# Graph layer with routed attention: value bias loaded early, first scores inside the key products, norm shifts added where the turned rows are evicted, second norm's gain and shift folded into W1

### Which function is being tuned?

```python
normed = _ln(hs, g1, b1)                       # norm with gain and shift
scores = sigmoid(normed @ Wr + br)
_, idx = top_k(-scores, 188)                   # the routed rows
q, kk, v = normed @ Wq + bq, normed @ Wk + bk, normed @ Wv + bv      # 12 heads of 64
ctx = softmax(q @ kk.T / 8) @ v                # q only needed for routed rows
attn_out = ctx @ Wo + bo
pooled = (scores / (sum(scores) + 1e-6)) @ normed
mix_out = (normed + scores * pooled) @ Wm + bm
h = hs + where(routed, attn_out, mix_out)
n2 = _ln(h, g2, b2)
out = x + h + gelu(n2 @ W1 + bf1) @ W2 + bf2
```

### What does the change do?

What it does, in the order of the program:

- GpSimd multiplies by the gain only; the shift (`s1c`, one number for each partition and chunk) is added at the eviction of the turned tiles, which are turned in pairs, bank by bank of PSUM: six transposes' banks become three of 2 x 250 columns for two tiles. The shift's share of the router's logit, of the pooled row and of the selected rows is added by small operations.
- The value bias `bv` has a place of its own and is loaded at the beginning of the block. VectorE's wait before the attention's loop is for this load only; that for Wo, `bo` and the ranks comes at unit 20.
- The first unit's scores are computed after 12 of the 18 key products, into banks 3 to 5, and its exponentials are taken before the last products' evictions.
- The second norm's gain is multiplied into W1 when that is split; its shift becomes 18 one-column products with the unsplit W1, added to `bf1`. GpSimd has no part in the second norm left, and the loads of `gain2` and `shift2` are gone.

```diff
 @block.sync
-                load(0)
                 sp.dma_start(g["gain"][:, :], spread(a["L0_ffn_g1"], NT)).then_inc(smt, 16)
-                sp.dma_start(g["shift"][:, :], spread(a["L0_ffn_b1"], NT)).then_inc(smt, 16)
+                load(0)
+                load_columns("s1c", "L0_ffn_b1", s1l)
+                load_columns("wrc", "L0_ffn_Wr", s1l)
                 load(1)
...
+                for n, src in (("bq", "L0_ffn_bq"), ("bk", "L0_ffn_bk"), ("bf1", "L0_ffn_bf1"), ("g2c", "L0_ffn_g2"), ("s2c", "L0_ffn_b2")):
+                    load_columns(n, src, ltl)
+                sp.dma_start(g["bv"][:, :], spread(a["L0_ffn_bv"], TH)).then_inc(bvl, 16)
...
                 sp.wait_ge(rd, 16)
-                sp.dma_start(g["bv"][:, :], spread(a["L0_ffn_bv"], TH)).then_inc(wol, 16)
                 sp.dma_start(g["rrow"][:, :], spread(scr["rank"], TH)).then_inc(wol, 16)
                 sp.dma_start(g["bo"][:, :], spread(a["L0_ffn_bo"], TH)).then_inc(wol, 16)
                 sp.dma_start(g["wo"][:, :, :], chunked(a["L0_ffn_Wo"])).then_inc(wol, 16)
                 sp.dma_start(g["w1raw"][:, :, :], chunked(a["L0_ffn_W1"])).then_inc(w1r, 16)
-                for n, src in (("gain2", "L0_ffn_g2"), ("shift2", "L0_ffn_b2")):
-                    sp.dma_start(g[n][:, :], spread(a[src], NT)).then_inc(n2l, 16)
 @block.gpsimd
-                    affine(nrm[:, t, :], small("gain"), small("shift"), aff)
+                    nc.gpsimd.tensor_tensor(nrm[:, t, :], nrm[:, t, :], small("gain"), ALU.mult).then_inc(aff, 1)
...
                 for t in range(T):
-                    pool.wait_ge(ha2, t + 1)
-                    affine(g[f"n2{t % 2}"][:, :], small("gain2"), small("shift2"), af2)
-                    if t in (5, 8):
-                        for n in range(t - 5, t - 2):
-                            add_x1(n)
-                for t in range(6, T):
                     add_x1(t)
 @block.scalar
-                def high(t):
-                    act.wait_ge(tr, t + 1)
-                    nc.scalar.activation(part(hh, t), turned(t), ACT.Copy).then_inc(hi, 1)
+                def high(j):
+                    for b in range(3):
+                        act.wait_ge(tr, 3 * j + b + 1)
+                        for k in (2 * b, 2 * b + 1):
+                            last = nc.scalar.activation(pair_part(hh, j, k), psum[:, pair_bank(j, b), (k % 2) * PAIR:(k % 2 + 1) * PAIR],
+                                                        ACT.Identity, bias=g["s1c"][:, k:k + 1])
+                        last.then_inc(hi, 1)
...
-                act.wait_ge(mm, ROWS + COLG)
-                exponentials(0)
+                    if n == SCORE_AT + 1:
+                        exponentials(0)
...
-                nc.scalar.activation(g["w1h"][:, :, :], g["w1raw"][:, :, :], ACT.Copy).then_inc(w1hi, 1)
+                for k in range(KC):
+                    nc.scalar.activation(g["w1h"][:, k, :], g["w1raw"][:, k, :], ACT.Copy, scale=g["g2c"][:, k:k + 1]).then_inc(w1hi, 1)
 @block.tensor
-                scores(0)
+                for n, (u, i, c) in enumerate(colg):
...
+                    if n == SCORE_AT:
+                        scores(0)
...
                 last.then_inc(ctr, 1)
+                pe.wait_ge(w1r, 16)
+                for o in range(FK):
+                    for k in range(KC):
+                        last = nc.tensor.matmul(psum[:, 3, o:o + 1], g["w1raw"][:, k, o * 128:(o + 1) * 128], g["s2c"][:, k:k + 1],
+                                                start=(k == 0), stop=(k == KC - 1))
+                last.then_inc(bp, 1)
...
                 def transposes2(t):
-                    pe.wait_ge(af2, 2 * t + 2)
+                    pe.wait_ge(ha2, t + 1)
 @block.vector
-                def low(t):
-                    dve.wait_ge(hi, t + 1)
-                    nc.vector.tensor_tensor(part(hl, t), turned(t), part(hh, t).bitcast(F32), ALU.subtract).then_inc(lo, 1)
+                def low(j):
+                    for b in range(3):
+                        dve.wait_ge(hi, 3 * j + b + 1)
+                        for k in (2 * b, 2 * b + 1):
+                            last = nc.vector.scalar_tensor_tensor(pair_part(hl, j, k), psum[:, pair_bank(j, b), (k % 2) * PAIR:(k % 2 + 1) * PAIR],
+                                                                  g["s1c"][:, k:k + 1], pair_part(hh, j, k).bitcast(F32), ALU.add, ALU.subtract)
+                        last.then_inc(lo, 1)
...
                 maximum(0)
-                dve.wait_ge(wol, 64)
+                dve.wait_ge(bvl, 16)
                 for u in range(U):
...
+                    if u == 20:
+                        dve.wait_ge(wol, 48)
```

More of the change, by code:

```diff
@@ L1469, in _build @@
     overlay("c", 60736, [("hh", [128, KC, N], F32R), ("hl", [128, KC, N], F32R)],
-            [("hf", [NT, T, D], F32)] + [(f"p{s}", [TH, N], F32) for s in range(2)] + [(f"pt{s}", [NT, T, TH], F32) for s in range(2)]
+            [("hf", [NT, T, D], F32)] + [("p1", [TH, N], F32)] + [(f"pt{s}", [NT, T, TH], F32) for s in range(2)]
             + [("mm0", [NT, D], F32), ("mm1", [NT, D], F32), ("xt0", [NT, D], F32)],
             [("hf_", [NT, T, D], F32), ("fh", [128, FK, N], F32R), ("fl", [128, FK, N], F32R)])
-    overlay("s", 7680, [("qt", [128, KC, TOP], F32), ("pooled_w", [NT, D], F32)], [("n20", [NT, D], F32), ("n21", [NT, D], F32)])
+    overlay("s", 10752, [("qt", [128, KC, TOP], F32), ("pooled_w", [NT, D], F32), ("bv", [TH, D], F32)], [("n20", [NT, D], F32), ("n21", [NT, D], F32)])
     for n in ("z", "e", "idx", "rank", "ties", "earlier_", "score", "unrouted", "std", "r", "r1", "var", "var1", "tmp", "s1", "b1", "hb", "r2", "b2"):
         got[n] = allocate(top)("f_" + n, [NT, T], F32)
-    for n, c in (("br", 1), ("total", 1)):
-        got[n] = allocate(top)("f_" + n, [NT, c], F32)
-    for n, c in (("bq", KC), ("bk", KC), ("bf1", FK)):
+    got["br"] = allocate(top)("f_br", [NT, 1], F32)
+    for n, c in (("bq", KC), ("bk", KC), ("bf1", FK), ("s1c", KC), ("wrc", KC), ("g2c", KC), ("s2c", KC), ("stot", KC), ("zp", 1), ("total", 1)):
         got[n] = allocate(top)("f_" + n, [128, c], F32)
@@ L1482, in _build @@
     got["iotaj"] = allocate(top)("f_iotaj", [TH, 2], F32)
-    overlay("m", 79264,
+    overlay("m", 76192,
             [(f"wh{s}", [128, KC, UW], F32R) for s in range(2)] + [(f"wl{s}", [128, KC, UW], F32R) for s in range(2)]
             + [(f"raw{s}", [128, KC, UW], F32) for s in range(2)]
-            + [("sel", [NT, T, TOP + 1], F32), ("srow", [NT, N], F32), ("junk", [NT, N], F16), ("iota", [NT, TOP], F32), ("before", [NT, NT], F32),
+            + [("sel", [NT, T, TOP + 1], F32), ("srow", [128, N], F32), ("junk", [NT, N], F16), ("iota", [NT, TOP], F32), ("before", [NT, NT], F32),
                ("nselt", [128, KC, TOP], F32), ("ptb", [128, KC, NT], F32), ("wr", [NT, D], F32), ("gain", [NT, D], F32),
[L1488 to L1492, removed]
+               ("bm", [NT, D], F32)] + [(f"ms{s}", [NT, 2, UW], F32) for s in range(3)],
+            [("selt", [TH, 2, N], F32R), ("wo", [128, KC, D], F32), ("bo", [TH, D], F32), ("ctxs", [TH, 2, D], F32),
+             ("ctxt", [128, KC, TOP], F32), ("gap", [TH, 568], F32), ("p0", [TH, N], F32), ("rrow", [TH, N], F32), ("ao", [TH, 2, D], F32), ("w1raw", [128, KC, FF], F32)],
+            [("selt_", [TH, 2, N], F32R), ("h2", [128, KC, N], F32R), ("l2", [128, KC, N], F32R)])
     def ffn_block():
@@ L1513, in ffn_block @@
         RB = 3
+        SCORE_AT = 12
         U = 2 * H
@@ L1530, in ffn_block @@
             w1r, w1hi, w1lo, w2r, w2hi, w2lo = (sem("f_" + n) for n in ("w1_loaded", "w1_high", "w1_low", "w2_loaded", "w2_high", "w2_low"))
-            st2, sq2, nb, ha2, af2, tr2, hi2, lo2 = (sem("f_2_" + n) for n in ("stats", "root", "ready", "hats", "affine", "turned", "high", "low"))
+            st2, sq2, nb, ha2, tr2, hi2, lo2 = (sem("f_2_" + n) for n in ("stats", "root", "ready", "hats", "turned", "high", "low"))
             f1, fhi, flo, gel, f2, fin = (sem("f_" + n) for n in ("w1_product", "f_high", "f_low", "gelu", "w2_product", "out_ready"))
             otl, oth, osd = sems("f_x1_loaded", 3), sem("f_x1_added"), sem("f_out_stored")
-            n2l, bfl = sem("f_gain2_loaded"), sem("f_bf2_loaded")
+            bfl, s1l, bvl = sem("f_bf2_loaded"), sem("f_shift1_loaded"), sem("f_bv_loaded")
+            zp, zc, bp, bd = (sem("f_" + n) for n in ("shift_logit", "shift_logit_sum", "w1_shift", "w1_bias"))
             block = ctx.enter_context(nc.Block())
@@ L1542, in turned, with pair_bank, pair_part, score_bank @@
                 return psum[:, s:s + 2, 0:3 * NT].rearrange("p h (k n) -> p h k n", k=3)
+            PAIR = 2 * NT
+            def pair_bank(j, b):
+                return 3 + (3 * j + b) % 5
+            def pair_part(m, j, k):
+                return m[:, k, j * PAIR:(j + 1) * PAIR]
             def bank(q):
                 return q % RB
+            def score_bank(u):
+                return 3 - 3 * (u % 2)
```

(81 more changed lines are left out.)

50 lines of the change are left out of this document (23 added, 27 removed).

### What did one profiled run look like?

How to read it: one execution, slowest core, us unless ns; L and a number is a source line. 1 busy time by engine, 2 the same in 40 slices (tenths; PEclk the granted TensorE clock), 3 DMA queues, 4 the chain that set the end, 5 groups by cost and what they waited for, 6 DMA issues and landing times. The chain is left out here.

```text
span 4082.8 us, 52967 instructions
## 1 busy us (share of the span) xinstructions
PE 3632.1 (89%) x19874; PEld 3130.4 (77%) x19874; DVE 1847.7 (45%) x3849; ACT 1138.4 (28%) x1827; POOL 1679.6 (41%) x1489
## 2 busy tenths in 40 slices
PE   4999999999999999898999989987788667988987
PEld 3778887788788788788888888876676656975667
DVE  5502311135555555355555545557767533403343
ACT  1212321211111121233333433333344313012322
POOL 0388886000000000477777777757767204000014
PEclk9999999999999999999999999999888778985568
DMA  3343445322222222555555555554545422221001
GB/s 110 105 117 91 102 112 152 120 93 96 84 85 85 82 84 76 143 165 168 162 170 164 163 169 162 162 148 144 180 136 147 84 77 68 72 73 59 35 27 65
DMA packets 273109, 463.36 MB, mean 113 GB/s; under 512 B 50002, under 2 KB 144439, under 8 KB 272730
## 3 DMA queue, kind: packets, MB, share of 16 engines
q1 hardware_dynamic: 203478, 310.18, 23.9%
q0 software_dynamic: 69376, 149.80, 14.7%
HBM read 296.80 MB, written 162.67 MB: 113 GB/s over the span
## 5 line engine op out<-in xcount | busy, mean ns | idle before, releaser
L143 PE MATMUL psum<-r_wh,turned_high 128*125 128x512 f32 (+1 forms) x4200 | 1448.5, 345 | 1.5 <-ACT ys L814 1.5
L144 PE MATMUL psum<-r_wl,turned_high 128*125 128x512 f32 (+1 forms) x4200 | 1429.7, 340 | 0.0
L146 PE MATMUL psum<-r_wh,turned_low 128*125 128x512 f32 (+1 forms) x4200 | 1427.4, 340 | 0.0
L143 PEld LDWEIGHTS psum<-r_wh,turned_high 128*125 128x125 f32 x4200 | 792.1, 189 | 100.9 <-ACT ys L814 1.8
L146 PEld LDWEIGHTS psum<-r_wh,turned_low 128*125 128x125 f32 x4200 | 791.2, 188 | 99.5
L144 PEld LDWEIGHTS psum<-r_wl,turned_high 128*125 128x125 f32 x4200 | 791.0, 188 | 97.9
L814 ACT ACTIVATE ys<-psum 125x512 f32<-125x512 f32 x510 | 304.6, 598 | 1626.2 <-PE psum L146 1551.1
L1218 DVE SCALAR_TENSOR_TENSOR yl<-yg,edge_weights,yh 128x512 fp32r<-128x512 f32 (+1 forms) x724 | 415.4, 615 | 456.7 <-ACT yh L785 456.3
L1087 POOL DMA_INDIRECT scratch_table<-records x330 | 433.5, 1314 | 257.7 <-DVE tile_of L1317 156.1
L785 ACT ACTIVATE yh<-yg,edge_weights 128x512 fp32r<-128x512 f32 (+1 forms) x724 | 396.8, 606 | 322.7 <-DMA yg<-scratch_ya,table 190.8
L972 PE MATMUL psum<-yh,sel 128*125 128x512 f32 (+1 forms) x724 | 262.6, 374 | 212.0 <-DVE yl L1218 110.5
(11 more groups left out here) (346 smaller groups left out, 4419.3 us busy)
## 6 DMA issues: line engine op xcount, KB each, us to landing
scratch_ya<-ys SPq DMA_DIRECT2D x340, 250.0 KB
r_raw<-in_L_gnn_W_rel SPq DMA_DIRECT2D x34, 1536.0 KB, 8.9
scratch_yb<-ys SPq DMA_DIRECT2D x170, 250.0 KB
r_raw<-in_L_gnn_W_rel SPq DMA_DIRECT2D x34, 768.0 KB, 7.3
g_bias<-scratch_count SPq DMA_DIRECT2D x20, 322.3 KB
edge_weights<-scratch_inv,table POOLq DMA_INDIRECT x362, 4.2
yg<-scratch_ya,table POOLq DMA_INDIRECT x362, 4.7
yg<-scratch_yb,table POOLq DMA_INDIRECT x362, 4.2
```

The source lines that it names most:

```text
L143: nc.tensor.matmul(o, lh, rh, start=start, stop=False)
L144: nc.tensor.matmul(o, lh, rl, start=False, stop=False)
L146: last = nc.tensor.matmul(o, ll, rh, start=False, stop=stop)
```

### How long did it take before?

| | |
|---|---|
| median of 3 | 4082.42 us (4080.83 to 4092.05) |
| profiled execution, its own time / its span | 4084.63 us / 4082.8 us |
| TensorE matmuls busy | 3632.1 us (89%) |
| VectorE, ScalarE, GpSimd busy | 1847.7, 1138.4, 1679.6 us |
| mean granted TensorE clock | 0.92 |

### What was expected?

The prediction took TensorE, by its waits and its clock, to set the block's end. Its terms, 26 + 10 + 14 - 6 = 44 us, taken from 4082.4, gave 4038 us, between 4018 and 4054.

### What happened to the run time?

New time over old: 0.9907, so faster.

| | before | after |
|---|---|---|
| median | 4082.03 us (4 runs, 4080.83 to 4092.05) | 4045.53 us (4 runs, 4042.99 to 4051.61) |
| profiled execution: its own time / its span | 4084.63 / 4082.8 us | 4051.61 / 4049.9 us |
| TensorE matmuls busy | 3632.1 us | 3646.6 us |
| GpSimd busy | 1679.6 us | 1624.3 us |

The ratio is 0.9907, with a 95% interval from 0.9888 to 0.9927: 36.5 us faster by the medians.

A forecast was written before the change was run, and what follows sets the result against it.

The forecast's parts named there:

- Attention: Attention after unit 0: the 30.9 us wait goes, a new one for the second f_xt comes, unit 3 resumes near 3688; gain 26.
- The mis-sized term: Landing of the second f_xt in attention, issued behind W1's load and the f_mm reload: estimated near 3686.
- Front: First norm: GpSimd's chain halves, but VectorE still waits for f_bm; about 10 of the 27.6 us won.
- Second norm: Second norm: each of three chunks loses GpSimd's two passes ahead of its last transposes; 14 of the 22.1 us won.
- Added products: 18 one-column products, 36 instructions at no more than 0.27 us each, partly under the context's copy: cost 6 us.
- Clock: Attention: the new stall leaves the clock at 0.50 for the rest, as before, with TensorE busy throughout.

### Why was the prediction right?

The kernel became 36.5 us faster (4082.0 to 4045.5 us, ratio 0.9907); 44 were forecast, 4038 us in a range of 4018 to 4054. The main cause of the gain is that attention no longer waits for Wo's group of loads, a stall of 30.9 us; it is worth only 20 us net, because a wait of 13.8 us for a row's load took its place. The rest is 12.7 us at the first norm and 14.2 in the second, less 6.1 us for the added products. The terms of attention and of the clock did not come out as they were reasoned; a unit below is one head of one half of the routed rows, 24 in all, counted from 0.

- **Attention.** Forecast: the long stall goes; a new one comes, since the second row's tile is loaded by a queue that has W1's load in front of it; after it unit 3 resumes near 3688; 26 us net. Measured: the wait was of this kind, but unit 3 went on at 3691.5, and the stage gained 22.5 us less the 2.4 for the first unit's scores inside the key products: 20.1, 5.9 short of the forecast. The kernel before with only this part changed gained 14 us by the medians and 18 in the block; there two more loads, of the second norm's gain and shift, stood in that queue. With Wo, W1, `bo` and the ranks loaded between the rows' tiles the new stall was gone and the block 14.4 us shorter: the tile's place behind these four loads is the cause of the new stall.
- **The mis-sized term** is the landing of that tile. I put it 39 us after the key products' end (3686 against 3646.9); it took 45.4 (3690.0 against 3644.6). The issue of the other tile's reload, `f_mm`, ahead of it alone held the queue for 7.02 us, and then it took 14.9 us from its issue (3675.1) to its landing, where I had put some 10. That is 6.3 us too few in attention's term, and the largest error of the sum. I had named only Wo and W1 as what has to pass. The trace points to two smaller loads as well: from 3677 to 3683 the DMA share was 0.31 at 121 GB/s, and from 3683 to 3689 0.13 at 50 GB/s. The second pair is also what the loads of the ranks and `bo`, onto 94 partitions and 0.74 MB in sum, show alone (0.13 at 52 GB/s from 3656 to 3658). A share of 0.13 of 16 engines is two engines. So the tile's last 6 us were probably spent on two engines that the ranks and `bo` had held up. No run moved these two loads alone, so this is not shown.
- **Front.** Forecast 10 us, with VectorE's wait for the mix bias as the next limit; measured 12.7 by the traces. The mix bias was that limit: it came 19.9 us after the block's first load (20.2 before), and the first products began 22.8 us after it in place of 29.0. That is 6.2 of the 12.7 us; the rest was won while the products ran. With the first norm alone put back the kernel took 4060.0 us, 14.5 more, and its block 14.1 more. TensorE's wait for GpSimd went from 27.6 to 19.4 us.
- **Second norm.** Forecast 14 us; measured 14.2 from the products with Wo to the end. With GpSimd's two passes put back that stretch grew by 16.6 us and TensorE waited 21.1 us for GpSimd again; the added products were gone as well, and the block grew by 8.7 us in all. By the times alone this is not clear of the spread: two of that kernel's four lie at 4045 us, where the changed kernel's are, and two at 4058 and 4059.
- **Added products.** Forecast 6 us; measured 6.1 between the context's turning and the products with Wo, of 7.53 us that the 36 instructions take.
- **Clock.** Forecast: the new stall leaves it at 0.50 for the rest of attention. It was at 0.50, with TensorE busy for 170.95 of 174 us, but not for this reason, and in that the forecast had luck. The clock fell at about 3652, 26 us before the new stall began at 3677.8, and since the key products TensorE had waited for only 0.70 and 0.65 us. With the four loads between the rows' tiles it held 1.00 until a wait of 3.1 us and was at 0.50 from there on. With the first row's tile loaded sooner as well, it held 1.00 in the profiled execution for three units, of 5.2 us in place of 9.94, and fell at a wait of 2.8 us. With a second buffer for these tiles no wait at attention's start was longer than 0.70 us; one execution of three took 3934.8 us, and the others took 4031 and 4036, the last with the clock down all the same. So the clock can decide more of attention's time than all that this change won. An estimate: 20 units by 9.94 - 5.19 us are 95 us, and the fast one of those times lies 96 us below the next. What makes it fall in one execution and not in another stays open.

In sum: 20.1 + 12.7 + 14.2 - 6.1 = 40.9, the block's 40.8 us, against 26 + 10 + 14 - 6 = 44. Attention came out 5.9 us under and the front 2.7 us over, so it is partly luck that the sum came out closer than its largest term. The medians give 36.5: the block began 7.9 us later in the profiled execution after than in the one before, and by up to 11 us sooner or later in the profiles of this study, though nothing ahead of it was changed.

The changed kernel around the fall of the clock:

```profile
3648.95 0.78 PE L1908 MATMUL psum<-ident,f_p 94*125 94x94 f32 x5 [0.65 <-ACT f_pt L1696]
```

```profile
3650.00:3652.00 2.00, 2.00 (x6) 0.63 (x4) 0.00 (x0) 1.84 (x5) 0.00 (x0) 0.93 0.32 131
3652.00:3654.00 2.00, 2.00 (x12) 1.92 (x11) 1.75 (x3) 0.00 (x0) 0.00 (x0) 0.50 0.35 133
```

### What carries over to other kernels?

When a wait for a group of loads is narrowed to the one that is needed, list what the waiting engines ask for next and where those loads stand in the same queue: here 13.8 us of a 30.9 us stall came back as a wait for a 375 KB tile behind 4.2 MB of weights, ranks and bias, most of which was not needed for 200 us. Load what is consumed step by step ahead of what is consumed at the end, and let the latter follow in pieces: that won 14.4 us of the block. Another issuing engine did not help here (4044.5 against 4045.5 us), since the bytes share the DMA engines. In a long stage of small matmuls look at the clock, stretch by stretch: two executions of one program lay 96 us apart, most likely by it, and a comparison of two kernels can be lost in that.

### What did the runs show of the hardware?

- Attention's matmuls (64 or 94 rows in use for scores and transposes, 125 rows and 64 moving columns in the products with v) never brought the clock back up in any profiled execution, though TensorE was busy for 98% of 174 us at 0.50 in the changed kernel. The products with Wo, with 128 rows and 384 moving columns, did so some 4 us after their start at 3922.59 in the kernel before:

```profile
3924.00:3926.00 2.00, 2.00 (x5) 0.93 (x4) 1.00 (x1) 0.00 (x0) 0.00 (x0) 0.50 0.32 131
3928.00:3930.00 2.00, 2.00 (x7) 0.97 (x6) 0.00 (x0) 0.00 (x0) 0.00 (x0) 1.00 0.00 0
```

  The changed kernel's 36 one-column instructions, with 128 rows too, did not (0.50 from 3896 to 3904). What makes the difference is not shown. The Trainium skill, page "TensorE: Matmul & The Clock Gate", section "What's actually happening", says that activity releases the throttle and that the state follows from how busy TensorE has been recently; for attention, busy at 0.50 to its end, the trace does not agree.
- The same matmuls can also run on at the 1.00 with which they start, for three units in one profiled execution: 5.19 us a unit against 9.94.
- One program gave 3934.81, 4031.24 and 4035.51 us on one core.
- Loads onto 125 partitions (`f_mm`, `f_xt`) ran at 131 GB/s with a DMA share of 0.32 in the changed kernel:

```profile
3648.00:3652.00 4.00, 3.35 (x14) 1.62 (x13) 1.60 (x4) 2.64 (x6) 0.00 (x0) 0.96 0.32 131
```

  The Trainium skill, page "DMA: Bandwidth & Descriptors", section "Why a DMA increments its semaphore by 16 and not by 1", says that a transfer is split over the largest number of DMA engines, at most 16, that divides its outer dimension. For 125 rows that makes 5 of 16, a share of 0.31, by which this trace agrees.
